# A first attention whose parts are stored and loaded head by head, the first head ahead of the others

## The diff under test

The weights and bias of the first projection are reordered on the host, so that partition r * 16 + c of a part holds feature r of position c. A part is then stored head by head: each head has, for each row, one run of 16 x 128 elements in the scratch. A store writes it in pieces of 128 elements (256 bytes) where it wrote 512 (1 KB); a load of one row of one head is one piece of 4 KB where it was 16 pieces. The barrier now issues the loads of head 0 (keys, then a third of its queries), then those of heads 1 to 3 on other semaphores; ScalarE issues the other two thirds of head 0's queries. VectorE reorders the keys of head 0 alone before the first step, and those of heads 1 to 3 within the order of steps; the loads of the keys of chunk 1 move behind that. An exponential waits for those stores alone whose buffers it overwrites.

```diff
@@ -2118,15 +2118,16 @@
             return (ebuf[:, o:o + 512], [ebuf[:, o + 512 + 256 * i:o + 768 + 256 * i].bitcast(BF16) for i in range(3)],
                     ebuf[:, o + 1280:o + size])
 
-        def load_run(q, kind, i, o, side, p0, p1, lo, hi, done):
-
-            o = o.rearrange("r (c t) -> r c t", c=16 if kind == 0 else 4)
-            v = ins["scratch"][side, :, 8 * p0:8 * p1, :].rearrange("c r t -> r c t")
-            if kind == 0:
-                o, v = o[:, :, lo * 128:hi * 128], v[:, :, i * 512 + lo * 128:i * 512 + hi * 128]
-            else:
-                o, v = o[:, lo:hi, :], v[:, 4 * i + lo:4 * i + hi, :]
-            q.e.dma_start(o, v).then_inc(*done)
+        def store_runs(q, i, j, part, done):
+
+
+            q.e.dma_start(ins["scratch"][0, 4 * i:4 * i + 4, 8 * j:8 * j + 8, :].rearrange("g r (c t) -> (r c) g t", c=16),
+                          part.rearrange("p (g t) -> p g t", g=4)).then_inc(*done)
+
+        def load_run(q, i, o, side, p0, p1, lo, hi, done):
+
+            o = o.rearrange("r (c t) -> r c t", c=4)[:, lo:hi, :]
+            q.e.dma_start(o, ins["scratch"][side, 4 * i + lo:4 * i + hi, 8 * p0:8 * p1, :].rearrange("c r t -> r c t")).then_inc(*done)
 
         KEY_RUNS = ((0, 0, 3), (1, 1, 3), (1, 0, 1), (2, 2, 3), (2, 0, 2))
 
@@ -2151,7 +2152,7 @@
             def sp(q):
                 e = q.e
                 e.dma_start(wq, ins["wqT0"]).then_inc(*pre_in[m % 2].land(m))
-                e.dma_start(bcol, ins["L0_attn_bq"].rearrange("(p a) -> p a", a=1)).then_inc(*pre_in[m % 2].land(m))
+                e.dma_start(bcol, ins["bq0"].rearrange("(p a) -> p a", a=1)).then_inc(*pre_in[m % 2].land(m))
                 e.dma_start(wo, ins["wuT0"]).then_inc(*pre_in[m % 2].land(m))
                 e.dma_start(bub, ins["L0_attn_bu"].partition_broadcast(128)).then_inc(*pre_in[m % 2].land(m))
 
@@ -2180,13 +2181,17 @@
             def late(q):
                 q.wait_ge(*qk_third.at(m, 0))
                 for j in range(3):
-                    q.e.dma_start(ins["scratch"][0, :, 8 * j:8 * j + 8, 0:512], parts[j]).then_inc(*scr_in[0].land(m))
+                    store_runs(q, 0, j, parts[j], scr_in[0].land(m))
 
             def issue(q):
                 q.wait_ge(*scr_in[0].at(m))
                 for j, p0, p1 in KEY_RUNS:
-                    load_run(q, 0, 0, key_rows_of(src, j, p0, p1), 0, p0, p1, 0, 4, k_first.land(m, 0))
-                load_run(q, 0, 0, qq[0:24, :], 0, 0, 3, 0, 4, q_first.land(m, 0))
+                    load_run(q, 0, key_rows_of(src, j, p0, p1), 0, p0, p1, 0, 1, k_first.land(m, 0))
+                load_run(q, 0, qq[0:24, :], 0, 0, 3, 0, 1, q_first.land(m, 0))
+                for j, p0, p1 in KEY_RUNS:
+                    load_run(q, 0, key_rows_of(src, j, p0, p1), 0, p0, p1, 1, 4, k_second.land(m, 0))
+                for r in (0, 24, 48):
+                    load_run(q, 0, qq[r:r + 24, :], 0, 0, 3, 1, 4, q_second.land(m, 0))
 
             return Pre(sp, (wq, wk, wv, wo, bcol, bub, ebuf, qq, src), pe=pe, act=act, dve=dve, late=late, issue=issue)
 
@@ -2241,14 +2246,18 @@
                 ahead(i)
                 if 8 <= i < 12:
                     order.append(("place", 0, i - 8))
+                if kind == 0 and i in (4, 13):
+                    order.append(("keys", 0, 1 + i // 13))
             if kind == 0:
                 order.append(("values", 0, 0))
             for i in range(128):
                 t, u = i // 8, i % 8
                 if kind == 0 and t > 4 and t % 4 == 1 and u == 2:
                     order.append(("finish", t // 4 - 1, 0))
-                if i % 32 in (8, 14, 20, 26) and i // 32 + 1 < 4:
-                    order.append(("keys", i // 32 + 1, (i % 32 - 8) // 6))
+                if kind == 0 and i == 3:
+                    order.append(("keys", 0, 3))
+                if kind == 0 and i % 32 in (12, 18, 24, 30) and i // 32 + 1 < 4:
+                    order.append(("keys", i // 32 + 1, (i % 32 - 12) // 6))
                 order.append(("b", t, u))
                 ahead(i + AHEAD)
 
@@ -2287,8 +2296,7 @@
 
             def queries(z, t, b):
                 if kind == 0:
-                    o = (t % 4) * 128 + b * 32
-                    return z.rearrange("p (c t) -> p c t", c=16)[:, :, o:o + 32]
+                    return z[:, (t % 4) * 2048:(t % 4 + 1) * 2048].rearrange("p (c t) -> p c t", c=16)[:, :, b * 32:(b + 1) * 32]
                 o = (t % 4) * 2048 + b * 512
                 return z[:, o:o + 512]
 
@@ -2299,8 +2307,9 @@
             def pieces_ready(q, t):
                 i = t // 4
                 if kind == 0:
-                    q.wait_ge(*(q_first if i == 0 else q_load[i % 2]).at(n, i))
-                    q.wait_ge(*q_others.at(n))
+                    if t == 0:
+                        q.wait_ge(*q_others.at(n))
+                    q.wait_ge(*(q_first if t == 0 else q_second if i == 0 else q_load[i % 2]).at(n, i))
                     q.wait_ge(*k_set.at(n, i, t % 4))
                 else:
                     for first, second, load in ((q_first, q_second, q_load), (k_first, k_second, k_load)):
@@ -2490,7 +2499,8 @@
                         q.wait_ge(*at_av.at(n, t - 1, u // 4))
                     else:
                         for i in stores:
-                            q.wait_ge(*scr_in[i].at(n))
+                            if kind == 3 or i * 1792 < (u + 1) * 1024 and u * 1024 < (i + 1) * 1792:
+                                q.wait_ge(*scr_in[i].at(n))
                     for j in range(2):
                         q.wait_ge(*at_b.at(n, t, u, j))
                         e.activation(er[u][:, j * 512:(j + 1) * 512], b_bank(t, u, j), ACT.Exp, bias=0.0,
@@ -2505,7 +2515,7 @@
                 if kind == 0:
                     q.wait_ge(*scr_in[0].at(n))
                     for r in (24, 48):
-                        load_run(q, 0, 0, pieces[0][0][r:r + 24, :], 0, 0, 3, 0, 4, q_others.land(n))
+                        load_run(q, 0, pieces[0][0][r:r + 24, :], 0, 0, 3, 0, 1, q_others.land(n))
                 for i, k in proj:
                     project(i, k)
                 if kind == 3:
@@ -2549,12 +2559,13 @@
                         q.wait_ge(*qk_second.at(n, i))
                         e.tensor_tensor(rem, rem, parts[1], ALU.subtract).then_inc(*qk_rest.tick(n, i))
 
-                def order_keys(i, lo, hi, key):
-                    q.wait_ge(*(k_first.at(n, 0) if i == 0 else k_src.at(n, i)))
+                def order_keys(i, g):
+                    q.wait_ge(*(k_first.at(n, 0) if i == 0 and g == 0 else k_second.at(n, 0) if i == 0 else k_src.at(n, i)))
                     if i >= 2:
                         q.wait_ge(*at_b.at(n, 4 * i - 5, 7, 1))
-                    e.tensor_copy(pieces[i % 2][1][0:72, :].rearrange("p (g c t) -> p g c t", g=16, c=16)[:, 4 * lo:4 * hi, :, :],
-                                  src[0:72, :].rearrange("p (c g t) -> p g c t", g=16, c=16)[:, 4 * lo:4 * hi, :, :]).then_inc(*k_set.tick(n, i, key))
+                    s = slice(g * 2048, (g + 1) * 2048)
+                    e.tensor_copy(pieces[i % 2][1][0:72, s].rearrange("p (b c t) -> p b c t", b=4, c=16),
+                                  src[0:72, s].rearrange("p (c b t) -> p b c t", b=4, c=16)).then_inc(*k_set.tick(n, i, g))
 
                 def stage_a(t, u):
                     b, half = u // 2, u % 2
@@ -2601,11 +2612,10 @@
                     for i, k in proj:
                         project(i, k)
                 else:
-                    for j in range(4):
-                        order_keys(0, j, j + 1, j)
+                    order_keys(0, 0)
                 for s, i, u in order:
                     if s == "keys" and kind == 0:
-                        order_keys(i, u, u + 1, u)
+                        order_keys(i, u)
                     elif s == "a":
                         stage_a(i, u)
                     elif s == "split":
@@ -2685,7 +2695,7 @@
                         q.wait_ge(*at_b.at(n, 4 * i - 5, 7, 1))
                     q.wait_ge(*scr_in[i if kind == 0 else 0].at(n))
                     for r in (0, 24, 48):
-                        load_run(q, kind, i, pieces[i % 2][0][r:r + 24, :], 0, 0, 3, lo, hi, landing(i, lo, (q_first, q_second, q_load)))
+                        load_run(q, i, pieces[i % 2][0][r:r + 24, :], 0, 0, 3, lo, hi, landing(i, lo, (q_first, q_second, q_load)))
 
                 def load_keys(i, lo, hi):
                     if kind == 0:
@@ -2696,7 +2706,7 @@
                             q.wait_ge(*at_b.at(n, 4 * i - 5, 7, 1))
                         q.wait_ge(*scr_in[1].at(n))
                     for j, p0, p1 in KEY_RUNS:
-                        load_run(q, kind, i, key_rows_of(src if kind == 0 else pieces[i % 2][1], j, p0, p1), len(ws) - 1, p0, p1, lo, hi,
+                        load_run(q, i, key_rows_of(src if kind == 0 else pieces[i % 2][1], j, p0, p1), len(ws) - 1, p0, p1, lo, hi,
```

(8 more changed lines are left out.)

## The computation

```python
def _L0_attn_ref(x, wq, bq, wu, bu):          # x is the layernormed input, HEADS = 16
    b, s, emb = x.shape
    hd = emb // HEADS
    q = jnp.einsum('bse,oe->bso', x, wq) + bq
    qh = q.reshape(HEADS, b, s, hd)
    kh = qh
    vh = qh
    scale = 1.0 / math.sqrt(emb)
    scores = jnp.einsum('hbqd,hbkd->hbqk', qh, kh) * scale
    attn = jax.nn.softmax(scores, axis=-1)
    out = jnp.einsum('hbqk,hbkd->hbqd', attn, vh)
    out = out.reshape(b, s, emb)
    return jnp.einsum('bse,oe->bso', out, wu) + bu
...
x = x + 0.5 * _L0_ffn_ref(_layernorm(x, axis=-1), ...)
x = x + _L0_attn_ref(_layernorm(x, axis=-1), L0_attn_wq, L0_attn_bq, L0_attn_wu, L0_attn_bu)
x = x + 0.5 * _L0_ffn_ref(_layernorm(x, axis=-1), ...)
```

## The kernel as it stood

| | |
|---|---|
| time, median of 3 runs | 1897.41 us (1896.42 to 1897.43) |
| the profiled execution's own time | 1902.18 us |
| its span | 1900.4 us |
| granted TensorE clock, mean of the span | 0.887 |
| busy: TensorE, VectorE, ScalarE, GpSimd | 82%, 65%, 54%, 34% |
| DMA over the span | 53 GB/s |

### Profiler output for the unedited kernel

The page is one execution under the profiler, slowest core; times in us unless marked ns, Lnnn a source line. Parts: engine busy times, 40 slices in busy tenths (PEclk is TensorE's granted clock), DMA queues, the critical chain, the costliest instruction groups (busy, mean ns, idle before and its releaser), DMA issues.

```text
span 1900.4 us, 25690 instructions
## 1 busy us (share of the span) xinstructions
PE 1566.6 (82%) x9076; PEld 1078.6 (57%) x9076; DVE 1239.4 (65%) x2903; ACT 1028.3 (54%) x1862; POOL 646.2 (34%) x675
## 2 busy tenths in 40 slices
PE   4998399998799699859989877985695799995596
PEld 3776133333477588538869756974594222224586
DVE  5687388884688743564346865774484688865476
ACT  2554278787454355345447624752374378882264
POOL 3674200001377200223055657664434100002632
PEclk9998579999799799969989987987697699996798
DMA  4110714400221200010000010003272722300355
GB/s 149 59 55 12 141 28 51 51 1 1 75 68 38 67 1 1 1 45 1 1 11 1 1 45 1 1 1 103 65 217 60 171 45 41 51 1 23 115 170 151
DMA packets 109590, 100.71 MB, mean 53 GB/s; under 512 B 18566, under 2 KB 95350, under 8 KB 109240
## 3 DMA queue, kind: packets, MB, share of 16 engines
q1 hardware_dynamic: 104702, 92.23, 20.7%
q0 software_dynamic: 3968, 6.05, 0.9%
q10 hardware_dynamic: 792, 0.79, 0.2%
HBM read 85.26 MB, written 13.81 MB: 52 GB/s over the span
## 4 chain that ended last, share of the span: by engine, by line
PE 29%; DVE 15%; ACT 3%; issue 3%; another core or an unknown queue 3%; DMA 2%; POOL 2%; SPq 1%; POOLq 1%; DVEq 0%; ACTq 0%
PE bank L93 6%; PE bank L94 6%; PE bank L95 6%; DVE x L1511 5%; PE bank L2349 2%; PE bank L2394 2%; PE bank L2379 2%; DVE mx L2566 2%; DVE hl L1999 1%; DVE st L201 1%; POOL rs L219 1%; PE bank L184 1%; PE bank L1868 1%; DVE xn L240 1%
## 5 line engine op out<-in xcount | busy, mean ns | idle before, releaser
L2566 DVE TENSOR_REDUCE mx<-bank 128x1 f32<-128x512 f32 (+1 forms) x512 | 317.8, 679 | 69.4 <-PE bank L2349 69.3
L2496 ACT ACTIVATE e<-bank 128x512 f32<-128x512 f32 x512 | 266.9, 603 | 59.0 <-PE bank L2379 58.3
L2379 PE MATMUL bank<-qq,kk 99*128 99x512 bf16 (+1 forms) x512 | 163.1, 394 | 5.3 <-ACT e L2496 5.3
L2633 POOL TENSOR_TENSOR osb<-ot,rc 128x128 f32<-128x128 f32 x32 | 13.9, 435 | 441.1 <-DVE rc L2591 441.1
L1527 POOL TENSOR_TENSOR midl<-mid,midh 128x512 fp32r<-128x512 f32 (+1 forms) x96 | 131.8, 1381 | 72.8 <-ACT midh L1447 72.6
L2379 PEld LDWEIGHTS bank<-qq,kk 99*128 99x128 bf16 (+1 forms) x512 | 39.7, 98 | 160.9 <-ACT e L2496 134.5
L1043 DVE TENSOR_TENSOR hl<-q,hh 128x512 fp32r<-128x512 f32 x64 | 44.8, 699 | 127.8 <-ACT hh L1013 105.8
L93 PE MATMUL bank<-wdh,midh 128*128 128x256 f32 (+1 forms) x384 | 112.9, 294 | 9.9 <-DVE x L1511 9.7
L2349 PE MATMUL bank<-qq,kk 72*128 72x512 bf16 x256 | 91.6, 420 | 30.8 <-DMA qq<-scratch 22.3
L2480 ACT CAST qq<-bank 3x512 bf16<-3x512 f32 (+1 forms) x128 | 73.9, 577 | 67.8 <-PE bank L2356 63.9
L218 POOL TENSOR_SCALAR rs<-mv 128x4 f32<-128x4 f32 x48 | 11.5, 239 | 290.8 <-DVE mv L205 289.6
(11 more groups left out here) (406 smaller groups left out, 4615.4 us busy)
## 6 DMA issues: line engine op xcount, KB each, us to landing
w<-in_L_ffn_W SPq DMA_DIRECT2D x30, 512.0 KB
w<-in_L_ffn_W SPq DMA_DIRECT2D x30, 256.0 KB
qq<-scratch SPq DMA_DIRECT2D x19, 384.0 KB
w<-in_L_ffn_w_kernel SPq DMA_DIRECT2D x16, 344.0 KB
w<-in_L_ffn_w_kernel SPq DMA_DIRECT2D x16, 320.0 KB
wo<-in_L_ffn_wo_kernel SPq DMA_DIRECT2D x16, 320.0 KB
w<-in_L_ffn_W SPq DMA_DIRECT2D x30, 128.0 KB
g<-sorted_x SPq DMA_DIRECT2D x26, 128.0 KB
```

Source lines behind the costliest of these rows:

```text
L2379: e.matmul(b_bank(t, u, j), keys(kk[0:K], t, b)[:, k * 128:(k + 1) * 128], queries(qq[0:K], t, b), start=True, stop=True).then_inc(*at_b.t ...
L2496: e.activation(er[u][:, j * 512:(j + 1) * 512], b_bank(t, u, j), ACT.Exp, bias=0.0, scale=scale).then_inc(*at_e.tick(n, t, u, j))
L2566: e.tensor_reduce(mxa[t % 3][:, o:o + nkb], bank[place_a["a", t, u, j]].rearrange("p (k n) -> p k n", k=nkb), X, ALU.max).then_inc(*at_max ...
```

## Forecast, written ahead of the run

The projection end at 202.65 us was taken as the floor for the first scores. Scores 20 us earlier, less 4 us given back to the later stores, made 16 us: 1881 us forecast, range 1874 to 1889.

## On the chip

Run time stayed within half a per cent, down by 0.32%.

| | time, median of 20 runs | lowest to highest |
|---|---|---|
| before | 1901.62 us | 1893.51 to 1905.92 |
| after | 1894.31 us | 1888.24 to 1899.95 |

The ratio after to before is 0.9968, with a 95% interval of 0.9957 to 0.9979: 6.1 us faster (4.0 to 8.2 us), where 16 us were predicted and the range began at 8 us.

The account below looks back on a forecast made before the run.

Parts of the forecast that it names:

- the rest of the kernel is shifted and not altered: Everything behind the attention's start and the held-up exponentials: claimed to come earlier unchanged, with no further gain or loss.
- The term for small stores: Nine later stores in 256 B pieces: 7 us of pieces become up to 27 us, delaying exponentials 4 us of 0 to 9.
- the sum's only deduction: At the first exponentials, which overwrite store buffers: 4 us of the 20 us given back to later stores.
- The term for sharing with ScalarE's queue: Loads of head 0 ahead of the first scores: 2 us added for sharing with ScalarE's queue.
- The 20 us at the start: First score matmuls, at 224.93 us before, were to start near 204.7 us, 20 us earlier.
- 3.4 us to move: Loading head 0's queries and keys, 0.59 MB at 174 GB/s, before the first scores: 3.4 us.
- 1.3 us of latency: Loads of head 0 before the first scores: about 1.3 us added for latency.
- the sum of 16 us: Whole kernel: 20 us won at the first scores less 4 us given back at the exponentials, 16 us faster.
- The floor: End of TensorE's last projection, 202.65 us, taken as the earliest the first scores could start.

## Review

### Why the prediction was wrong

The change makes the kernel 0.32% faster (ratio 0.9957 to 0.9979), 6.1 us, and 16 us were predicted. The direction, the place and the reason of the gain were right; what came back out of it was looked for in the wrong place.

- **The main cause of the gain** is that the first scores need only head 0 of the queries and keys. TensorE's wait for queries fell from 22.3 us to 6.1 us, and the first head closed 16.2 us earlier from the start of the projections. With the new storing and the new rows of 4 KB, but all four heads asked for at once, the wait was 19.8 us again and the time equal to before (ratio 1.0003, 0.9988 to 1.0018).
- **The step that failed** was the sentence that the rest of the kernel is shifted and not altered. The steps of chunk 1 (heads 4 to 7) came about 16 us earlier, but the transfers that feed them did not. Counted from the start of the projections, the DMA engines were done with chunk 1 at 53.3 us before and VectorE came to its first keys at 64.1 us, with no wait. After the change VectorE came to them at 55.5 us, the engines were done only at 57.6 us, and the keys landed at 58.8 us. TensorE stood for 4.04 us, and its clock then was 0.50 for 4.5 us, the 1.2 GHz level. From the first head's close to the third's it took 32.8 us in place of 27.25 us: 5.6 us of the 16.2 us. By an estimate from these rows it took both, the earlier steps and the later transfers: had the engines been done as early as before, the keys would have landed at about 54.4 us (53.3 us and the 1.1 us by which the landing came behind the engines' end), ahead of VectorE. The attention ended 9.4 us earlier in this profile, and 6.4 and 7.6 us earlier in two more kernels with the same first loads and the same wait.
- **That it is the work of the DMA engines**, and not the late issue of the loads: with the loads of these keys issued 6.9 us earlier they landed no earlier (59.2 us behind the projections, against 58.8 us) and the second head stayed 19.3 us behind. With the 0.84 MB of constant rows, which the first score matmuls of these heads do not need, moved behind the keys, the wait was gone without an earlier issue: 14.2 us between the heads, ratio 0.9925 (0.9901 to 0.9949). With the scores started 4 to 6 us sooner and the other loads in the order they had, the gap grew to 6.79 us and the ratio was 0.9962.
- **The term for small stores**, up to 27 us of pieces of which 4 us were to hold up the exponentials, was looked for in the wrong place. The first exponential came 22.3 us behind the first scores, against 21.7 us before, and 22.3 us again with all exponentials waiting for all stores: the sum's only deduction measured 0.6 us at most. The first three stores landed no later in pieces of 256 B, 2.0 to 2.2 us after issue against 2.3 to 2.4 us in pieces of 1 KB, though they kept the 16 engines busy for 1.9 us (a share of 0.594 over 3.2 us) against 1.5 us (0.431 over 3.4 us). The Trainium skill, "DMA: Bandwidth & Descriptors", Specifications, puts 512 B as the least transfer for full rate; the trace agrees in the engines' time and shows no loss in the landing.
- **What the small stores seem to have cost** is SyncE's time. The nine later ones took it 16.0 us to issue, against 10.2 us in pieces of 1 KB, and 16.3 to 17.7 us in six more kernels with the new stores, one of which asked for the loads of all four heads at once as before. Chunk 1's constant rows and queries stand behind them in SyncE's program: the constant rows were issued 5.7 us later than before (26.8 us behind the projections against 21.1 us), and from 218 to 224 us the engines moved 116 GB/s, against 217 GB/s. That this is why the transfers ended 4.3 us later is read from these rows; it was not tried.
- **The term for sharing with ScalarE's queue**, 2 us, was too small: those queries were issued at 198.44 us and held the scores until 208.99 us, though the keys of head 0 had landed by 201.77 us, 7.2 us before. Issued by SyncE ahead of the other heads, they let the scores start 0.8 us behind the last projection. "Issuing engines are not separate DMA queues" in the same page of the Trainium skill says that DMAs of all issuers run on the same engines and interleave, and the trace agrees.
- **The 20 us at the start** measured 17.1 us in the profile after, and 15.2 to 15.8 us in three more kernels with the same first loads. That it came so near is partly luck, as two errors worked against each other: the loads began 3.8 us sooner than the sum had them, counted from the start of the projections, and from the first load to the first scores it took 13.6 us, where the sum had 6.7 us (3.4 us to move, 1.3 us of latency, for which no row was named, and 2 us of sharing). That the sum of 16 us was met at the first head (16.2 us) is luck to the same degree. The floor, the end of the projections, was right: 0.8 us behind it is what a kernel reached that had all of head 0 ahead.

What stays open: how much of the wait for chunk 1 the slow issue of the nine stores makes, as no kernel had the new loads with the old stores, or the stores issued by another engine. The attention's 6.4 to 9.4 us and the 6.1 us measured agree, but the stretch behind the attention varies by several us from one execution to the next (1429.5 to 1440.3 us in the profiles, with the same code), so that the time can't be split finer. Why loads of 8 to 27 rows ran at about 100 GB/s with the engines mostly busy, where the first stores from 128 rows ran at about 200 GB/s, was not tried.

### What to carry to other kernels

When a load is split so that the first step can begin early, ask next what the DMA engines have to bring for the following steps, in what order, and when each is needed: an earlier start moves all the needs forward, and moves none of the transfers; here they even began later, behind stores that took longer to issue. Put last in the queue what is needed last; here moving 0.84 MB of constants behind the keys took the gain from 0.32% to 0.75%. And a wait that an engine shows for another engine is followed on until it reaches a DMA.

### What the runs showed of the hardware that was not expected

- Three stores of 128 KB in 512 pieces of 256 B each landed as fast as in 128 pieces of 1 KB (2.0 to 2.2 us against 2.3 to 2.4 us). Nine such stores, behind loads, took SyncE 16.0 to 17.7 us to issue, against 10.2 us.
- An issue 6.9 us earlier moved a landing by nothing while the engines were busy with what stood ahead.
- A gap of 4.04 us on TensorE was followed by 4.5 us at a granted clock of 0.50; a head that met it took 5.6 us longer than one that did not (19.8 us against 14.2 us).
